# A graph network's sheaf pass: TensorE sums messages last in a step, and the transposed one-hot is made a step ahead

## The chip, the cores and the metric

One core of a Trainium2 chip runs one program. The metric is device time in microseconds (us), from the start to the end of one execution. TensorE (PE in the rows), VectorE (DVE), ScalarE (ACT), GpSimd (POOL) and SyncE (SP) each run their own instruction list in order and meet at semaphores.

## What is computed

The reference stacks four graph layers on 12,500 nodes with 64 features and 212,500 edges that are sorted by destination: two SAGE convolutions, a sheaf Laplacian, a linear edge layer and a GIN layer. The change concerns the sheaf layer:

```python
xt = einsum over W1, W2 of x                    # 4 x 16 per node
xi, xj = xf[col], xf[row]                       # rows of destination and source
Fve = householder(mlp(cat(xi, xj)))             # 64+64 -> 16 -> relu -> 6 -> 4x4 orthogonal
Fue = householder(mlp(cat(xj, xi)))
msg = einsum('eka,ekb,ebh->eah', Fve, Fue, xjr) * dis[col] * dis[row]
agg = segment_sum(msg, col)
lap = elu(agg); out = (1 + tanh(eps)) * xr - lap
```

## The kernel before

The edges are cut into 208 groups of 1,024 (8 tiles of 128), 8 groups to an octet, 26 octets. Since destinations are sorted, each group's destinations lie in a window of 128 nodes whose start stands in winI, and the position of an edge in that window in rel (and, turned to rows, in the table tab_rel). A segment sum is a matrix product of messages with a one-hot matrix of the positions, added into acc at the window's start. There are five passes over the edges (SAGE0, SAGE1, SHEAF, LINEAR, GIN). In each, GpSimd gathers source rows, eight indirect transfers a group (L861), into a ring of four buffers (ringS 0 and 1, and the memory of srcI and dstI).

The sheaf pass is a software pipeline written out by hand in `skewed_octets` (L408). Step c of it works on four groups at once: the hidden layer of group c (hid), the vectors of group c-1 (vec), the messages of c-2 (mes) and the sums of c-3 (add). What each engine does in step c, in its order:

- SyncE (`sheaf_inputs`, L819, `hidden_inputs`, L721) waits until the positions of the group before were spread, loads 2 KB of positions of group c into relrow (L725; relrow and oneT lie in the tile that the rows call shared), reads the window's start and, once the products of group c-2 are done, loads the window's 128 rows into pqwin (L729). At two places of an octet it reloads gather indices (L718), and in the octets with node rows it loads old rows (L610) and stores new ones, `store_h3` (L612, transfer at L587).
- GpSimd waits for the message of group c-4 (`msg_ready`, L892), whose buffer it takes, and gathers.
- TensorE (`step`, L1507): spreads the positions of group c over 128 partitions (two products onesB x relrow into psC), then the parameters of c-1 (`parameters`, L1261, three products into psD, on hreT), then the sums of c-3 (32 products of msg and rest4 with onehot into psA), then the transposed products of c (24 small ones of pqwin with oneT and two of qp, into preT, which is part of psD).
- ScalarE (`step`, L1131): makes the transposed one-hot of group c (Abs at L1137 on psC, Relu at L1139, into oneT), copies qp (a helper, L912), waits for the sums of c-3, makes the one-hot of c-1 (nrel at L1145, eight Abs at L1148), the hidden layer's relu of c (`hidden`, L946, on preT into hreT), the one-hot's relu (L1155), the copies of the parameters of c (L951 to 957) and the square roots of the norms of c-1 (L961).
- VectorE (`sheaf`, L1724): vectors of c-1 and messages of c-2 interleaved. Near the end it adds the sums of c-3 into acc, for which it first loads the window's start from winI (`window_start`, L2164), and ends with the last product of the message (tile rest), which raises `msg_ready`.

Between VectorE's copies and ScalarE's order two waits matter to the steps below. ScalarE's wait ahead of the one-hot is for the group two before in the same buffer:

```python
if vec:
    h = vec.h
    act.wait_ge(summed[h], vec.summed(SHEAF))
```

and TensorE's wait ahead of the transposed products is

```python
held(pe, pe_turns, (qp_ready, hid.nth(NCH + 1)), (oneT_ready, hid.nth(1)),
     (pq_in[h], hid.scaled(64, 16 * (hid.c // 2 + 1))))
```

From the fourth octet on, finished node rows (512 at a time) go through beside the groups, at fixed places of an octet: `front` and `back` of each engine (staging, transposes, elu with an exponential, layer norm, store), for 23 octets.

Of the kernel before, what the change touches and what calls it, by code (L numbers as in the profile page):

```python
# [6 lines left out]
I32 = mybir.dt.int32  # L7
# [4 lines left out]
P = 128  # L12
UT = 8
# [3 lines left out]
OCT = 8  # L17
LEAD = 3
C = 64
# [44 lines left out]
def gnn_kernel(nc, x, src, dst, edge_attr_16, W_l0, W_r0, b_l0, W_l1, W_r1, b_l1, W_out, b_out,  # L64
# [19 lines left out]
    with ctx:  # L84
# [8 lines left out]
        def dram(name, shape):  # L93
# [31 lines left out]
                 for h in range(2)]  # L125
        winI = sb("winI", [P, NG], I32)
        acc = sb("acc", [P, NPAD])
# [389 lines left out]
        def _(sp):  # L517
# [189 lines left out]
            def sorted_():  # L707
                B = fast

                def refill(k, e):  # L710
# [5 lines left out]
                    for r in range(4):  # L716
                        held(sp, sp_turns, (landed[r], e.landed_by(k, r, e.s // 4)))
                    sp.dma_start(ixS[half_][:, :], tab_src[:, bass.ds(column, 4 * UT)])\  # L718
                        .then_inc(index_ready[half_], 16)

                def hidden_inputs(e):  # L721

                    held(sp, sp_turns, (rel_spread, e.nth(1)))
                    rows_ = tab_rel[bass.ds(e.scaled(OCT * UT, e.c * UT), UT), :]
                    sp.dma_start(relrow, rows_.rearrange("(o t) p -> o (t p)", o=1)).then_inc(rel_in, 16)  # L725
                    start = sp.value_load(winI[0:1, bass.ds(e.index(), 1)], min_val=0, max_val=N - P)
# [92 lines left out]
                def sheaf_inputs(e):  # L819
# [3 lines left out]
                    if e.s == 4:  # L823
                        refill(SHEAF, e)

                skewed_octets(sp, sheaf_inputs, lambda: None,
                              lambda s, j: load_xr(j, B) if s == 5 else None,
# [82 lines left out]
        def _(act):  # L910
# [193 lines left out]
            def sorted_():  # L1104
# [24 lines left out]
                ac = Chain(act, act_chain, start)  # L1129

                def step(hid, vec):  # L1131
                    if hid:

                        n = hid.nth(NCH + 1)
                        act.wait_ge(rel_spread, hid.nth(2))
                        act.wait_ge(preT_ready, hid.nth(NCH))
                        ac.add(nc.scalar.activation(oneT, psC[:, :], ACT.Abs, bias=negp[:, :]))  # L1137
                        ac.wait()
                        nc.scalar.activation(oneT, oneT, ACT.Relu, bias=1.0, scale=-1.0).then_inc(oneT_ready, 1)  # L1139
                        held(act, act_turns, (landed[hid.r], hid.landed(SHEAF)))  # L1140
                        copy(qp[:, :, :], ring[hid.r][:, :, C:C + 2 * H]).then_inc(qp_ready, 1)
# [9 lines left out]
                    if hid:  # L1151
                        hidden(n)
                    if vec:
                        ac.wait()
                        nc.scalar.activation(onehot[h][:, :, :], onehot[h][:, :, :], ACT.Relu, bias=1.0,  # L1155
                                             scale=-1.0).then_inc(onehot_ready[h], 1)
# [14 lines left out]
                def back(s, j):  # L1171
                    if s == 1:
                        keep_h3(j, mixA)

                act.wait_ge(stored, stores(B, SHEAF, NCH))
                skewed_octets(act, lambda e: step(e, e.before(1) if e.c else None),
                              lambda: step(None, Group(0, NG - 1)), front, back,
# [31 lines left out]
        def _(pe):  # L1209
# [257 lines left out]
            def sorted_():  # L1467
# [37 lines left out]
                pe.wait_ge(node["loop_T_copied"], at("loop_T_copied", 2, NCH - 1))  # L1505

                def step(hid, vec, add):  # L1507
                    if hid:
                        held(pe, pe_turns, (rel_in, hid.scaled(16 * OCT, 16 * (hid.c + 1))))
                        for t in range(2):  # L1510
                            last = mm(psC[:, t * 512:(t + 1) * 512], onesB[:, :], relrow[:, t * 512:(t + 1) * 512])
                        last.then_inc(rel_spread, 1)
                    if vec:
                        held(pe, pe_turns, (par_read, vec.nth(1 + NCH)))
                        parameters(vec.nth(NCH + 1))
                    if add:
                        held(pe, pe_turns, (msg_ready[add.h], add.pairs(3)))
                        held(pe, pe_turns, (added[1 - add.h], add.scaled(4, (add.c + 1) // 2 + 1 + NPAIR * SHEAF)))
                        held(pe, pe_turns, (onehot_ready[add.h], add.pairs(1 + NPAIR * SHEAF)), (added[add.h], add.summed(SHEAF)))
                        for n, lhs in enumerate((msg[add.h], rest4[add.h])):  # L1520
                            for u in range(UT):
                                last = mm(sums[0][0:C, :], lhs[:, u, :], onehot[add.h][:, u, :], start=(n + u == 0),
                                          stop=(n == 1 and u == UT - 1))
                        last.then_inc(summed[add.h], 1)
                    if hid:
# [3 lines left out]
                        for t in range(2):  # L1529
                            for q in range(4):  # L1530
                                u = t * 4 + q
                                for part in range(3):
# [4 lines left out]
                                      start=False)  # L1537
                        last.then_inc(preT_ready, 1)

                def trail():  # L1540
                    step(None, Group(0, NG - 1), Group(0, NG - 3))
                    step(None, None, Group(0, NG - 2))
                    step(None, None, Group(0, NG - 1))

                skewed_octets(pe, lambda e: step(e, e.before(1) if e.c else None, e.before(3) if e.c > 2 else None), trail,
                              lambda s, j: mix3(j, B) if s == 4 else None,
# [23 lines left out]
        def _(dve):  # L1570
# [16 lines left out]
            v.memset(dstI[:, g0:NG * UT], PAD_DST).then_inc(padded, 1)  # L1587
            v.memset(X[:, nfull:NB, :], 0.0).then_inc(padded, 1)
            v.memset(narrow[C:C + 1, :], 0.0).then_inc(cleared, 1)
            v.memset(w2bd[:, :], 0.0).then_inc(cleared, 1)  # L1590
# [62 lines left out]
            def windows_start():  # L1653
                dve.wait_ge(win_summed, 1)
                ch.add(v.tensor_scalar(winF, psA[:, 0:NG], float(N - P), None, ALU.min))
                ch.wait()
                v.tensor_copy(winI[:, :], winF)
                tt(by_group(relF), by_group(dstF), along(winF, 2, UT), ALU.subtract).then_inc(rel_ready, 1)
# [497 lines left out]
            def sorted_():  # L2156
# [7 lines left out]
                def window_start(e):  # L2164
                    return dve.value_load(winI[0:1, bass.ds(e.index(), 1)], min_val=0, max_val=N - P)  # L2165

# [61 lines left out]
                def front(s, j):  # L2228
# [6 lines left out]
                    if s == 7:  # L2235
                        norm_rows(3, j, B)

                def step(vec, mes, add_):
# [12 lines left out]
                def trail():  # L2251
                    step(Group(0, NG - 1), Group(0, NG - 2), Group(0, NG - 3))
# [3 lines left out]
                skewed_octets(dve, lambda e: step(*(e.before(n) if e.c >= n else None for n in (1, 2, 3))), trail,  # L2256
                              front, lambda s, j: None,
# [47 lines left out]
```

## Time and profile before

| what | us |
|---|---|
| median of 3 runs | 10,899.2 |
| lowest and highest run | 10,898.38 and 10,900.62 |
| the profiled execution's own time | 10,899.94 |
| its span, first to last instruction | 10,898.1 |

The profile is of one execution. Its pages list busy time by engine, groups of instructions by source line (a line can be that of a helper: L1211 is every matrix product, L1575 every two-operand instruction of VectorE, L912 every copy of ScalarE, so tiles tell which is meant), who waited for whom, and the instructions in order of time. TensorE's ends are modelled. The granted clock is TensorE's, as a share of 2.4 GHz; it is either 0.5 or 1 at a time.

### The profile page before, as it was taken

Reading aid. Unit: us, or ns where it says so; the run is one execution under the profiler, and the core shown is the slowest. Engines: PE = TensorE matmul, PEld = TensorE weight load, DVE = VectorE, ACT = ScalarE, POOL = GpSimd, SP = SyncE. Lnnn points to the kernel's source line nnn. Section 1 sums busy time; section 2 is a strip of 40 time slices with the busy share of each in tenths; the row PEclk is TensorE's granted clock in tenths of the full one; section 3 lists DMA queues with packets and bytes.
Section 4 is the critical chain, followed back from the end, with each engine's and each line's share of the span. In section 5 each row is a group of like instructions: output and inputs, shape, how many; then the busy total and the mean of one; then the engine's idle time right before and its main releaser. Section 6 shows DMA issues by size and latency. Waiting matters only on the chain.

```text
span 10898.1 us, 169011 instructions
## 1 busy us (share of the span) xinstructions
PE 6063.0 (56%) x33212; PEld 5077.9 (47%) x33212; DVE 4546.7 (42%) x11039; ACT 2102.0 (19%) x5704; POOL 7772.3 (71%) x8227
## 2 busy tenths in 40 slices
PE   3555555535555555877777775344444455555556
PEld 2444444434444544666666664333333333333334
DVE  4444444413333333888888885122222222222222
ACT  1000000000000001666666663000000001111111
POOL 4777777677777775766666665777777767777775
PEclk8666666656666665888888886555655556656655
DMA  4111111122222221211111111111111111111111
GB/s 53 30 32 30 31 31 31 29 53 59 60 59 60 59 60 42 43 41 41 41 41 41 41 41 29 29 29 29 29 30 29 29 30 34 35 34 34 34 35 38
DMA packets 600927, 424.95 MB, mean 39 GB/s; under 512 B 425325, under 2 KB 468401, under 8 KB 600193
## 3 DMA queue, kind: packets, MB, share of 16 engines
q0 software_dynamic: 262912, 350.68, 15.2%
q1 hardware_dynamic: 324273, 64.68, 3.1%
q14 instruction: 698, 5.72, 0.2%
q10 hardware_dynamic: 13008, 3.28, 0.2%
q8 instruction: 36, 0.59, 0.0%
HBM read 386.43 MB, written 31.54 MB: 38 GB/s over the span
## 4 chain that ended last, share of the span: by engine, by line
POOL 51%; issue 24%; DVE 10%; PE 9%; ACT 3%; DVEq 1%; DMA 1%; POOLq 0%; SPq 0%; ACTq 0%
POOL ringS L861 26%; POOL srcI L861 12%; POOL dstI L861 12%; PE psA L1211 7%; ACT onehot L1148 2%; PE psD L1211 1%; DVE prod L1575 1%; PE psB L1211 1%; DVEq L2165 1%; DVE psB L1575 1%; DVE onehot L1575 1%; DVE work L1575 1%; DVE vecs L1575 1%; DVE vecA L1575 1%; DVE psB L1753 1%
## 5 line engine op out<-in xcount | busy, mean ns | idle before, releaser
L861 POOL DMA_INDIRECT ringS<-tab_h,ixS x3328 | 3143.1, 944 | 1254.6 <-issue 1033.1
L1575 DVE TENSOR_TENSOR acc<-acc,psA 64x128 f32 (+2 forms) x1040 | 293.8, 282 | 4136.2 <-PE psA L1211 4020.5
L1211 PE MATMUL psA<-onehot,msg 128*64 128x128 f32 x6656 | 1425.2, 404 | 1056.0 <-DVE onehot L1575 733.9
L1211 PE MATMUL psA<-onehot,ringS 128*65 128x128 f32 (+2 forms) x4992 | 1114.0, 415 | 1586.8 <-DVE onehot L1575 858.3
L861 POOL DMA_INDIRECT srcI<-tab_h,ixS x1664 | 1571.7, 945 | 507.4 <-issue 506.8
L1211 PEld LDWEIGHTS psA<-onehot,msg 128*64 128x64 f32 x6656 | 1285.3, 216 | 1312.6 <-issue 1310.7
L861 POOL DMA_INDIRECT dstI<-tab_h,ixS x1560 | 1473.4, 944 | 475.7 <-issue 475.4
L1211 PEld LDWEIGHTS psA<-onehot,ringS 128*65 128x65 f32 (+2 forms) x4992 | 1023.0, 257 | 1655.1 <-issue 1655.0
L1575 DVE TENSOR_TENSOR onehot<-psD,rel 128x1024 f32<-128x1024 f32 x832 | 1015.2, 1220 | 249.9 <-issue 249.9
L861 POOL DMA_INDIRECT ringS<-tab_sheaf,ixS x832 | 791.7, 952 | 459.0 <-issue 238.8
L1211 PE MATMUL psA<-onehot,srcI 128*65 128x128 f32 (+2 forms) x2496 | 559.2, 417 | 766.1 <-DVE onehot L1575 538.7
L1211 PE MATMUL psA<-onehot,dstI 128*65 128x128 f32 (+2 forms) x2340 | 527.8, 417 | 757.7 <-DVE onehot L1575 469.5
L1211 PEld LDWEIGHTS psA<-onehot,srcI 128*65 128x65 f32 (+2 forms) x2496 | 513.3, 259 | 804.2 <-issue 804.2
L1211 PEld LDWEIGHTS psA<-onehot,dstI 128*65 128x65 f32 (+2 forms) x2340 | 478.6, 256 | 797.4 <-issue 797.4
L912 ACT ACTIVATE stH<-hT 64x512 f32 (+3 forms) x75 | 47.2, 629 | 3362.9 <-DVE acc L1575 3362.9
L861 POOL DMA_INDIRECT srcI<-tab_sheaf,ixS x416 | 394.5, 948 | 233.1 <-issue 140.8
L1575 DVE TENSOR_TENSOR work<-psD,shared 128x1024 bf16<-128x1024 f32 x416 | 489.9, 1219 | 118.1 <-issue 118.1
L1148 ACT ACTIVATE onehot<-iotaB,nrel 128x128 f32<-128x128 bf16 x1664 | 508.6, 388 | 6.8
L861 POOL DMA_INDIRECT dstI<-tab_sheaf,ixS x416 | 396.1, 952 | 129.1 <-issue 125.3
L1211 PE MATMUL psA<-onehot,rest 128*64 128x128 f32 x3328 | 479.8, 307 | 0.0
L1211 PEld LDWEIGHTS psA<-onehot,rest 128*64 128x64 f32 x3328 | 467.9, 164 | 0.0
L1211 PE MATMUL psC<-webd,hreT 128*128 128x512 f32 x416 | 319.7, 860 | 95.2 <-ACT hreT L912 95.2
(253 smaller groups left out, 8252.3 us busy)
## 6 DMA issues: line engine op xcount, KB each, us to landing
side<-tab_h SPq DMA_DIRECT2D x9984, 0.2 KB
ringS<-tab_h,ixS POOLq DMA_INDIRECT x3328
side<-tab_h SPq DMA_DIRECT2D x3328, 0.5 KB
srcI<-tab_h,ixS POOLq DMA_INDIRECT x1664
dstI<-tab_h,ixS POOLq DMA_INDIRECT x1560
ringS<-tab_sheaf,ixS POOLq DMA_INDIRECT x832
attr<-in_edge_attr SPq DMA_DIRECT2D x207, 64.0 KB
srcI<-tab_sheaf,ixS POOLq DMA_INDIRECT x416
```

The lines of the kernel that those rows point to most:

```text
L861: pool.indirect_dma_start(slot, None, table[:, :], bass.IndirectOffsetOnAxis(ap=index, axis=0))\
L912: return nc.scalar.activation(out_, in_, ACT.Copy)
L1148: last = nc.scalar.activation(onehot[h][:, u, :], iotaB[:, :], ACT.Abs, bias=nrel[h][:, u:u + 1])
L1211: return nc.tensor.matmul(out_, lhsT, rhs, start=start, stop=stop)
L1575: return v.tensor_tensor(out_, a, b, op)
L1753: ch.add(v.reciprocal(inverse, sc[2][:, 0:S, :]))
L2165: return dve.value_load(winI[0:1, bass.ds(e.index(), 1)], min_val=0, max_val=N - P)
```

## The change

Five engines' lists are edited, for the sheaf pass only:

- TensorE: in step c the sums of c-3 move behind the transposed products of c. The spread of positions moves from the start of step c to behind the transposed products of step c-1, that is, group c+1 is spread in step c; group 0 is spread ahead of the loop.
- ScalarE: Abs and Relu of the transposed one-hot move from the start of step c to behind the hidden layer's relu of step c-1; group 0's ahead of the loop.
- SyncE: positions are loaded under the same count of spreads as before, which now is reached a step earlier; one more load follows the last group.
- VectorE: window starts are loaded eight at a time at the first step of an octet, in place of one in each step. winI is longer by 8 and shifted by 3, and cleared at the start.

```diff
@@ SyncE
+                def relative(e, first):
+                    held(sp, sp_turns, (rel_spread, e.nth(1)))
+                    rows_ = tab_rel[bass.ds(first, UT), :]
+                    sp.dma_start(relrow, rows_.rearrange("(o t) p -> o (t p)", o=1)).then_inc(rel_in, 16)
+
                 def hidden_inputs(e):
...
+                    relative(e, e.scaled(OCT * UT, e.c * UT))
+                    start = sp.value_load(winI[0:1, bass.ds(e.nth(SKEW), 1)], min_val=0, max_val=N - P)
@@ ScalarE
+                def transposed_one_hot(e):
+
+                    act.wait_ge(rel_spread, e.nth(2))
+                    ac.add(nc.scalar.activation(oneT, psC[:, :], ACT.Abs, bias=negp[:, :]))
+                    ac.wait()
+                    nc.scalar.activation(oneT, oneT, ACT.Relu, bias=1.0, scale=-1.0).then_inc(oneT_ready, 1)
+
                 def step(hid, vec):
                     if hid:
 
                         n = hid.nth(NCH + 1)
-                        act.wait_ge(rel_spread, hid.nth(2))
-                        act.wait_ge(preT_ready, hid.nth(NCH))
-                        ac.add(nc.scalar.activation(oneT, psC[:, :], ACT.Abs, bias=negp[:, :]))
-                        ac.wait()
-                        nc.scalar.activation(oneT, oneT, ACT.Relu, bias=1.0, scale=-1.0).then_inc(oneT_ready, 1)
+                        held(act, act_turns, (preT_ready, hid.nth(NCH)))
                         held(act, act_turns, (landed[hid.r], hid.landed(SHEAF)))
                         copy(qp[:, :, :], ring[hid.r][:, :, C:C + 2 * H]).then_inc(qp_ready, 1)
...
                     if hid:
                         hidden(n)
+                        transposed_one_hot(hid.before(-1))
@@ TensorE
+                def spread_rel(e):
+                    held(pe, pe_turns, (rel_in, e.scaled(16 * OCT, 16 * (e.c + 1))))
+                    for t in range(2):
+                        last = mm(psC[:, t * 512:(t + 1) * 512], onesB[:, :], relrow[:, t * 512:(t + 1) * 512])
+                    last.then_inc(rel_spread, 1)
+
                 def step(hid, vec, add):
-                    if hid:
-                        held(pe, pe_turns, (rel_in, hid.scaled(16 * OCT, 16 * (hid.c + 1))))
-                        for t in range(2):
-                            last = mm(psC[:, t * 512:(t + 1) * 512], onesB[:, :], relrow[:, t * 512:(t + 1) * 512])
-                        last.then_inc(rel_spread, 1)
                     if vec:
                         held(pe, pe_turns, (par_read, vec.nth(1 + NCH)))
                         parameters(vec.nth(NCH + 1))
-                    if add:
...
                     if hid:
...
                         last.then_inc(preT_ready, 1)
+                        spread_rel(hid.before(-1))
+                    if add:
...
+                        last.then_inc(summed[add.h], 1)
@@ VectorE
+                def window_starts(e):
+                    _, begins[:] = nc.values_load_multi_w_load_instructions(winI[0:1, bass.ds(e.nth(0), OCT)],
+                                                                            engines=[dve.engine], min_val=0, max_val=N - P)
+
                 def step(vec, mes, add_):
                     def adding():
-                        add(SHEAF, add_, window_start(add_))
+                        add(SHEAF, add_, begins[(add_.c + SKEW) % OCT])
...
+                def visit(e):
+                    if e.s == 0:
+                        window_starts(e)
+                    step(*(e.before(n) if e.c >= n else None for n in (1, 2, 3)))
```

## Rows read from the trace of the kernel before

**Rows 1.** Window table, sheaf pass: busy us (instructions) by engine, clock, DMA

```profile
4339.80:6679.00 2339.20, 1763.06 (x14290) 1494.06 (x14290) 2003.54 (x6584) 1571.20 (x4505) 1573.60 (x1655) 0.80 0.20 41
```

**Rows 2.** Tile rest: instructions, ns min/median/max, first and last start us

```profile
L1575 DVE TENSOR_TENSOR rest<-psB,ringS x104: 671/672/681, 4364.5 to 6659.2; 128x512 f32<-128x512 f32 x104
...
L1575 DVE TENSOR_TENSOR rest<-psB,dstI x52: 671/672/675, 4395.4 to 6678.3; 128x512 f32<-128x512 f32 x52
```

**Rows 3.** Groups, GpSimd, sheaf pass: busy us, mean ns, idle us, releasers

```profile
L861 POOL DMA_INDIRECT ringS<-tab_sheaf,ixS x823 | 783.0, 951 | 369.3 <-issue 236.3 <-DVE rest L1575 133.0
L861 POOL DMA_INDIRECT dstI<-tab_sheaf,ixS x416 | 396.1, 952 | 129.1 <-issue 125.3 <-DVE rest L1575 3.8
L861 POOL DMA_INDIRECT srcI<-tab_sheaf,ixS x416 | 394.5, 948 | 233.1 <-issue 140.8 <-DVE rest L1575 92.3
```

**Rows 4.** Timeline, TensorE, two steps: start, length us, instruction, idle before

```profile
5407.02 3.47 PE L1211 MATMUL psA<-onehot,msg 128*64 128x128 f32 x16 [2.11 <-DVE rest L1575]
5410.33 1.91 PE L1211 MATMUL psA<-onehot,rest 128*64 128x128 f32 x16
...
5415.47 0.43 PE L1211 MATMUL psD<-narrow,ones 1*128 1x96 f32 x2 [0.82 <-ACT hreT L946]
...
5422.03 0.37 PE L1211 MATMUL psD<-shared,pqwin 128*32 128x128 bf16 x12
...
5423.48 0.60 PE L1211 MATMUL psC<-shared,onesB 1*128 1x512 bf16 x2
```

**Rows 5.** Timeline, ScalarE, the same stretch

```profile
5412.61 2.44 ACT L1148 ACTIVATE onehot<-iotaB,nrel 128x128 f32<-128x128 bf16 x8
5414.96 0.36 ACT L946 ACTIVATE hreT<-psD 128x256 f32<-128x256 f32 x1
5415.23 1.04 ACT L1155 ACTIVATE onehot<-onehot 128x1024 f32<-128x1024 f32 x1
5416.51 0.38 ACT L912 ACTIVATE vecs<-psD 128x32 f32<-128x32 f32 x3 [0.24 <-PE psD L1211]
...
5417.14 0.60 ACT L912 ACTIVATE hT<-psB 64x512 f32 x1
5417.62 1.12 ACT L1137 ACTIVATE shared<-psC,negp 128x1024 bf16<-128x1024 f32 x1
5418.77 1.06 ACT L1139 ACTIVATE shared<-shared 128x1024 bf16<-128x1024 bf16 x1
5419.73 0.40 ACT L912 ACTIVATE qp<-srcI 128x256 f32<-128x256 f32 x1
```

**Rows 6.** Timeline, VectorE, the same stretch

```profile
5415.01 0.28 DVE L1575 TENSOR_TENSOR acc<-acc,psA 64x128 f32 x1 [0.58 <-issue]
...
5417.20 0.28 DVE L1575 TENSOR_TENSOR psB<-psD,par 128x32 f32<-128x32 f32 x2 [0.98 <-ACT par L912]
...
5426.20 0.67 DVE L1575 TENSOR_TENSOR rest<-psB,ringS 128x512 f32<-128x512 f32 x1
```

**Rows 7.** Timeline, all engines, the pass's first step

```profile
4341.97 0.40 ACT L912 ACTIVATE qp<-ringS 128x256 f32<-128x256 f32 x1
...
4342.51 0.62 PE L1211 MATMUL psD<-shared,pqwin 128*32 128x128 bf16 x12 [2.74 <-ACT qp L912]
...
4344.98 1.03 PE L1211 MATMUL psC<-shared,onesB 1*128 1x512 bf16 x2
```

**Rows 8.** Timeline, TensorE, sums behind products without a gap

```profile
5326.48 1.96 PE L1211 MATMUL psA<-onehot,msg 128*64 128x128 f32 x16
5328.28 1.91 PE L1211 MATMUL psA<-onehot,rest 128*64 128x128 f32 x16
```

**Rows 9.** Groups, ScalarE, sheaf pass: table loads

```profile
L1007 ACT ACT_TABLE_LOAD x23 | 29.5, 1283 | 0.4
L961 ACT ACT_TABLE_LOAD x23 | 29.5, 1283 | 0.4
```

**Rows 10.** Waits of SyncE's queue, sheaf pass: us in total, times, longest

```profile
SPq L366 <- DVE dstI L1889: 308.3, 23, 25.9
```

More of the change, by code:

```diff
@@ L125, in gnn_kernel @@
                  for h in range(2)]
-        winI = sb("winI", [P, NG], I32)
+        SKEW = 3
+        winI = sb("winI", [P, NG + OCT], I32)
         acc = sb("acc", [P, NPAD])
@@ L1175, in sorted_ @@
                 act.wait_ge(stored, stores(B, SHEAF, NCH))
+                transposed_one_hot(Group(0, 0))
                 skewed_octets(act, lambda e: step(e, e.before(1) if e.c else None),
@@ L1515, in step @@
                         parameters(vec.nth(NCH + 1))
-                    if add:
[L1517 to L1524, printed above, removed]
                     if hid:
@@ L1538, in step @@
                         last.then_inc(preT_ready, 1)
+                        spread_rel(hid.before(-1))
+                    if add:
+                        held(pe, pe_turns, (msg_ready[add.h], add.pairs(3)))
+                        held(pe, pe_turns, (added[1 - add.h], add.scaled(4, (add.c + 1) // 2 + 1 + NPAIR * SHEAF)))
+                        held(pe, pe_turns, (onehot_ready[add.h], add.pairs(1 + NPAIR * SHEAF)), (added[add.h], add.summed(SHEAF)))
+                        for n, lhs in enumerate((msg[add.h], rest4[add.h])):
+                            for u in range(UT):
+                                last = mm(sums[0][0:C, :], lhs[:, u, :], onehot[add.h][:, u, :], start=(n + u == 0),
+                                          stop=(n == 1 and u == UT - 1))
+                        last.then_inc(summed[add.h], 1)
                 def trail():
@@ L1543, in trail @@
                     step(None, None, Group(0, NG - 1))
+                spread_rel(Group(0, 0))
                 skewed_octets(pe, lambda e: step(e, e.before(1) if e.c else None, e.before(3) if e.c > 2 else None), trail,
@@ L1588, in _ @@
             v.memset(X[:, nfull:NB, :], 0.0).then_inc(padded, 1)
+            v.memset(winI[:, :], 0)
             v.memset(narrow[C:C + 1, :], 0.0).then_inc(cleared, 1)
@@ L1656, in windows_start @@
                 ch.wait()
-                v.tensor_copy(winI[:, :], winF)
+                v.tensor_copy(winI[:, SKEW:SKEW + NG], winF)
                 tt(by_group(relF), by_group(dstF), along(winF, 2, UT), ALU.subtract).then_inc(rel_ready, 1)
@@ L2164, in window_start @@
                 def window_start(e):
-                    return dve.value_load(winI[0:1, bass.ds(e.index(), 1)], min_val=0, max_val=N - P)
+                    return dve.value_load(winI[0:1, bass.ds(e.nth(SKEW), 1)], min_val=0, max_val=N - P)
                 def one_hot(k, e):
@@ L2236, in front @@
                         norm_rows(3, j, B)
+                begins = []
+                def window_starts(e):
+                    _, begins[:] = nc.values_load_multi_w_load_instructions(winI[0:1, bass.ds(e.nth(0), OCT)],
+                                                                            engines=[dve.engine], min_val=0, max_val=N - P)
                 def step(vec, mes, add_):
                     def adding():
-                        add(SHEAF, add_, window_start(add_))
+                        add(SHEAF, add_, begins[(add_.c + SKEW) % OCT])
                     if add_ and not mes:
@@ L2254, in trail @@
                     step(None, None, Group(0, NG - 1))
-                skewed_octets(dve, lambda e: step(*(e.before(n) if e.c >= n else None for n in (1, 2, 3))), trail,
+                skewed_octets(dve, visit, trail,
                               front, lambda s, j: None,
```

7 lines of the change are left out of this document (2 added, 5 removed).

## The prediction

> **What bounds the kernel now.** The change touches the sheaf pass alone, so the window table of that pass comes first [rows 1]: 2339.2 us, VectorE busy 2003.5 of them (86%), the other engines some 1570 to 1760, TensorE's granted clock 0.80. No engine is full. The second view gives the pace: the last product of a group's message (tile rest) is written first at 4364.5 and last at 6678.3 us [rows 2], so 207 steps take 2313.8 us, 11.18 us each. The third shows GpSimd's gathers [rows 3]: eight a group, 0.95 us each and 236.3 us of issue over 823 (0.29), 10.0 us a group, and in the whole pass only 133.0 + 92.3 + 3.8 = 229.1 us of waiting for VectorE's messages. Gathers and messages are nearly in balance.
>
> The timelines of one step tell what VectorE waits for. TensorE waits 2.11 us for a message and sums it from 5407.02 to 10.33 + 1.91 = 5412.24, 5.22 us [rows 4]. ScalarE waits for those sums, since the one-hot buffer is shared, starts the one-hot's eight Abs at 5412.61, the hidden layer's relu at 5414.96, and after TensorE's parameter products (5415.47) the copies of the parameters at 5416.51 [rows 4, 5]. VectorE begins its next step with them at 5417.20 and reaches its last product at 5426.20, 9.00 us later [rows 6]. Message, sums, one-hot, relu, parameters, one VectorE step: that chain spans two steps, and from the sums' start at 5407.02 to the end of that product at 5426.87 it takes 19.9 us, so it allows some 10 us a step. What keeps it there is overlap: while TensorE sums for 5.2 us, ScalarE makes the transposed one-hot (Abs, Relu) and copies qp.
>
> **The change part by part.** The order inside each engine is the program's, so I follow the waits. On TensorE a step becomes: parameters of c-1, transposed products of c (they wait for qp of c), spread of c+1, sums of c-3. On ScalarE: qp of c, wait for the sums of c-3, one-hot Abs of c-1, relu of c (needs the transposed products), Abs and Relu of c+1, one-hot relu, parameter copies of c, norms. Now TensorE's sums stand behind qp of the same step; ScalarE's one-hot, hidden relu and parameter copies stand behind the sums; and the next qp stands behind the copies. The two engines hand work to each other in turn, and only the parameter products still run beside ScalarE. One turn, start to start:
>
> - Hidden relu to Abs 0.27 (as to the one-hot relu, 5414.96 to 15.23), Abs to Relu 1.15, Relu to the one-hot relu 0.96 (as Relu to qp) [rows 5]; the one-hot relu itself between 1.04, its length, and 1.28, where it waited for TensorE [rows 5]: I take 1.04, since TensorE's products (some 1.5 us after the relu) are long done. 3.42 us, where the copies came 1.55 after the relu before.
> - Copies and norms to the next instruction, 5416.51 to 17.14: 0.63 [rows 5].
> - qp to the first transposed product, 4341.97 to 42.51: 0.54; the transposed products before the spread: 2.47 at the lower clock (4342.51 to 44.98) [rows 7], 1.45 at the upper one (5422.03 to 23.48) [rows 4]; the spread 0.60 [rows 4].
> - The sums: 5.22 after an idle stretch [rows 4], 3.71 (5326.48 to 28.28 + 1.91) behind products that left no gap [rows 8].
> - Sums to one-hot Abs, 5412.24 to 12.61: 0.37; Abs to hidden relu 2.35 [rows 4, 5].
>
> The terms that do not depend on the clock make 3.42 + 0.63 + 0.54 + 0.60 + 0.37 + 2.35 = 7.91 us. All slow: 7.91 + 2.47 + 5.22 = 15.60. All fast: 7.91 + 1.45 + 3.71 = 13.07. In one turn TensorE stands still twice, about 3.2 us from the sums to the parameter products (0.37 + 2.35 + 0.5) and about 3 us until qp; before, sums behind a 2.11 us gap ran their first half slowly (3.47 against 1.91 us) [rows 4]. So I take the transposed products slow. The sums then start inside a burst that has run 3 us: I take the middle of 3.71 and 5.22, 4.47. A step is 14.85 us.
>
> Work on node rows sits on ScalarE between norms and the next qp, so it adds to the turn in 23 octets: two table loads of 1.28 [rows 9] and three single instructions of about 0.60 (the hT copy's row [rows 5]), 4.4 us, 101 us in all. Sum: 207 x 14.85 + 101 = 3175 us against 2313.8, that is +861. The profiled execution took 10,899.9 us around a span of 10,898.1; its median is 0.7 lower, so 11,760 us.
>
> What costs nothing, and its cover: VectorE loads window starts once an octet rather than each step, which saves about 0.58 us of idle time a step [rows 6]; but its 9.0 us, begun 0.69 after the copies, stand in a turn of 14.85, so neither the saving nor eight values loaded at once shows (without that cover the saving is worth at most 0.58 x 208 = 121 us, the bound on the other side is the same sum lost). Gathers need 10.0 us and start when the message four groups older is done, two turns less VectorE's step ahead of the qp that wants them, some 20 us; their wait grows, and nobody waits for it. The message is ready long before TensorE reaches its sums; VectorE's add waits for the sums near the end of its step, about when they end. The extra spread, load, Abs and Relu behind the last group and the memset of winI are single instructions.
>
> SyncE's queue is the unclear part. The load of positions must now be there a step earlier, and once an octet it stands behind the store of h3, for which that queue waits 308.3 us in 23 waits, 13.4 each [rows 10]. The least is 0, the most 13.4 an octet, 308 us. The store's release hangs on ScalarE's std in the step before, which comes about 0.65 us after its copies, while the spread is wanted 3.8 us after them (0.63 + 0.54 + 2.47 and the std): I take 0, and keep 308 for the range.
>
> **The clock, row and rule.** The rows show both levels, 2.4 GHz in [rows 8] and 1.2 GHz for the first half of the sums in [rows 4]. The change puts transposed products, spread and sums side by side. The Trainium skill (Perfetto Trace Analysis, section Matmul Optimizations) says that TensorE scales its power with use and wants matmuls issued back to back in batches. By that rule the joined burst would run at the upper level and a step would take 13.07 us; the trace before agrees only where no gap comes first.
>
> **The rivals.**
> 1. The burst keeps the upper clock: 207 x 13.07 + 101 - 2313.8 = +493, 11,390 us. For it: the burst without a gap [rows 8]. Against it: two gaps of about 3 us in every turn, in a trace where half a batch behind a gap of 2.11 us was slow [rows 4]. Chance 0.17.
> 2. Faster. The sums leave the chain from message to parameters, and the two-step chain gets shorter by them, so that gathers bind at 10.0 us a group. It decides at ScalarE's wait for the sums ahead of the one-hot: if that wait is met before qp is copied, the turn falls below 10 us. Its price is all of GpSimd's waiting, 229.1 us [rows 3]: 10,671 us. For it: TensorE's wait for messages [rows 4]. Against: the wait names the sums of the same step, which follow that qp. Chance 0.08.
> 3. SyncE's queue puts the whole wait for the store on the chain: 11,760 + 308 = 12,068 us. Chance 0.08.
> 4. Nothing moves, should ScalarE's added and TensorE's shortened stretch offset each other: 0.02. That the change does not do what it says needs a reordering by an engine, of which no row shows any.
>
> **How the numbers follow.** The forecast has the remaining 0.65, its own range 13.9 to 15.6 us a step, 11,560 to 11,920. The range of 8 in 10 takes in rival 1 and a third of SyncE's bound on top of the slow end: 11,370 to 12,020. A measurement of this kernel tells about 0.2% (22 us) from no change. Faster 0.08, same 0.02, slower 0.90.
>
> **What would show it.** In the changed trace: the hidden relu every 13 to 15.6 us; ScalarE idle ahead of nrel for the transposed products, spread and sums together, 6 to 8.3 us, in nearly each step; TensorE waiting for qp, no longer for the message; Abs and Relu between hidden relu and one-hot relu, copies about 3.4 us after the relu; GpSimd idle 4 us or more a group; TensorE's clock below 0.80; VectorE without its idle time ahead of acc but waiting for the copies. Wrong would be: sums that start before the transposed products, a step near 10 us with gathers back to back, or steps that wait for the load of positions.

## The result, and the profile of the changed kernel

The changed kernel takes 12,176.4 us (median of 4 runs, 12,174.9 to 12,181.5) against 10,898.8 for the kernel before on the same chip: 1.1173 times as long, 95% interval [1.1158, 1.1189], or 1,278 us more. The forecast was 861 us more; the result lies 156 us above the end of the range.

The sheaf pass in one window, columns as in [rows 1]:

```profile
4339.80:7957.00 3617.20, 2334.66 (x14287) 1876.06 (x14280) 2010.47 (x6584) 1531.45 (x4504) 1568.02 (x1653) 0.61 0.11 26
```

and the tile rest in the same window, as in [rows 2]:

```profile
L1586 DVE TENSOR_TENSOR rest<-psB,ringS x104: 671/672/681, 4363.1 to 7931.1; 128x512 f32<-128x512 f32 x104
...
L1586 DVE TENSOR_TENSOR rest<-psB,dstI x52: 672/672/676, 4409.8 to 7956.6; 128x512 f32<-128x512 f32 x52
```

From 4363.1 to 7956.6 the 207 steps take 3593.5 us, 1,279.7 more than before: the whole difference of the two kernels is in this pass. VectorE, ScalarE and GpSimd have as much work as before to within 3%. TensorE has the same number of products, but they fill 2334.7 us where it was 1763.1, at a mean granted clock of 0.61 where it was 0.80. So two things are to be told apart: engines that wait for each other, and products that have become longer.

One turn of a plain step, on TensorE (columns as in [rows 4]):

```profile
6484.96 0.54 PE L1219 MATMUL psD<-shared,pqwin 128*32 128x128 bf16 x12 [2.38 <-ACT qp L915]
...
6487.34 1.03 PE L1219 MATMUL psC<-shared,onesB 1*128 1x512 bf16 x2
6488.30 3.67 PE L1219 MATMUL psA<-onehot,msg 128*64 128x128 f32 x16
6491.77 2.75 PE L1219 MATMUL psA<-onehot,rest 128*64 128x128 f32 x16
6497.74 0.71 PE L1219 MATMUL psD<-narrow,ones 1*128 1x96 f32 x2 [3.22 <-ACT hreT L949]
```

on ScalarE (as in [rows 5]):

```profile
6480.34 0.36 ACT L949 ACTIVATE hreT<-psD 128x256 f32<-128x256 f32 x1
6480.60 1.10 ACT L1137 ACTIVATE shared<-psC,negp 128x1024 bf16<-128x1024 f32 x1
6481.73 1.06 ACT L1139 ACTIVATE shared<-shared 128x1024 bf16<-128x1024 bf16 x1
6482.70 1.04 ACT L1162 ACTIVATE onehot<-onehot 128x1024 f32<-128x1024 f32 x1
6483.64 0.35 ACT L915 ACTIVATE vecs<-psD 128x32 f32<-128x32 f32 x3
...
6484.27 0.45 ACT L915 ACTIVATE qp<-ringS 128x256 f32<-128x256 f32 x1
6494.64 0.21 ACT L1151 ACTIVATE nrel<-rel 128x8 f32 x1 [9.93 <-PE psA L1219]
6494.89 2.44 ACT L1154 ACTIVATE onehot<-iotaB,nrel 128x128 f32<-128x128 bf16 x8
6497.24 0.36 ACT L949 ACTIVATE hreT<-psD 128x256 f32<-128x256 f32 x1
```

and on VectorE (as in [rows 6]):

```profile
6484.30 0.28 DVE L1586 TENSOR_TENSOR psB<-psD,par 128x32 f32<-128x32 f32 x2 [5.24 <-ACT par L915]
...
6494.65 0.28 DVE L1586 TENSOR_TENSOR acc<-acc,psA 64x128 f32 x1 [2.40 <-PE psA L1219]
```

Read them as one loop: hidden relu at 6480.34, one-hots, parameter copies, qp at 6484.27; only then can TensorE start the transposed products (it was idle 2.38 us for qp), spread, and sums, which end at 6491.77 + 2.75 = 6494.52; all that time ScalarE stands idle, 9.93 us, for the sums; then comes the one-hot, and the next hidden relu at 6497.24. The turn is 16.90 us, and on these two engines nothing in it runs beside anything else but the parameter products. VectorE begins with the copies and now waits at both its ends; in the whole pass TensorE waits for it once (12.2 us) and ScalarE once (7.3 us), so its late start does not set the pace.

The waits of the whole pass (us in total, times, longest), first from the list of all engines:

```profile
ACT nrel L1151 <- PE psA L1219: 2046.8, 206, 10.8
...
PE psD L1219 <- ACT qp L915: 622.7, 207, 5.3
```

from TensorE's own list:

```profile
PE psC L1219 <- DMA shared<-tab_rel: 7.6, 22, 0.4
```

and from that of SyncE's queue:

```profile
SPq L367 <- DVE dstI L1901: 691.1, 23, 32.7
```

The wait for the sums comes in 206 of 208 steps, all but the pass's first two. The load of positions, which stands behind the store in SyncE's queue, delays the spread by 7.6 us in the whole pass, although that queue itself now waits 691.1 us where it was 308.3 [rows 10]. GpSimd, whose own list is not edited, waits longer for messages, 794.5 + 462.7 + 272.8 = 1,530.0 us where it was 229.1 [rows 3], and that is a consequence: ScalarE's qp waits for a gather in three steps of the pass, 2.2 + 2.2 + 1.3 = 5.7 us in all.

### The profile page after: what moved, and what is told of

Read it like the earlier page. It is cut to its first block, busy times and chain, and to the rows that moved or that the text cites. A ratio compares the mean times of both kernels' runs of the same rounds, so it can differ in the third digit from the quotient of the medians.

```text
span 12173.0 us, 168117 instructions
## 1 busy us (share of the span) xinstructions
PE 6643.3 (55%) x33214; PEld 5463.3 (45%) x33214; DVE 4554.3 (37%) x11040; ACT 2065.0 (17%) x5706; POOL 7770.9 (64%) x8227
## 4 chain that ended last, share of the span: by engine, by line
POOL 38%; PE 25%; issue 19%; ACT 9%; DVE 6%; DVEq 1%; DMA 1%; ACTq 0%; SPq 0%; POOLq 0%
POOL ringS L864 19%; PE psA L1219 17%; POOL srcI L864 9%; POOL dstI L864 9%; PE psD L1219 5%; ACT onehot L1154 4%; DVE work L1586 2%; PE psC L1219 2%; DVE onehot L1586 2%; ACT shared L1137 2%; PE psB L1219 1%; DVEq L2177 1%; ACT vecs L915 1%; ACT qp L915 0%; ACT hreT L949 0%
## 5 line engine op out<-in xcount | busy, mean ns | idle before, releaser
L1219 PE MATMUL psA<-onehot,msg 128*64 128x128 f32 x6656 | 1504.2, 420 | 756.5 <-DVE onehot L1586 742.7
L1219 PEld LDWEIGHTS psA<-onehot,msg 128*64 128x64 f32 x6656 | 1349.7, 225 | 1171.5 <-issue 1171.4
L864 POOL DMA_INDIRECT ringS<-tab_sheaf,ixS x832 | 790.1, 950 | 1098.3 <-DVE rest L1586 794.5
L864 POOL DMA_INDIRECT srcI<-tab_sheaf,ixS x416 | 395.3, 950 | 600.3 <-DVE rest L1586 462.7
L864 POOL DMA_INDIRECT dstI<-tab_sheaf,ixS x416 | 393.5, 946 | 384.1 <-DVE rest L1586 272.8
L1219 PE MATMUL psA<-onehot,rest 128*64 128x128 f32 x3328 | 566.7, 343 | 0.0
L1219 PE MATMUL psD<-shared,pqwin 128*32 128x128 bf16 x4992 | 221.5, 304 | 625.4 <-ACT qp L915 625.4
L1219 PEld LDWEIGHTS psA<-onehot,rest 128*64 128x64 f32 x3328 | 559.8, 188 | 0.0
```

What stands on the lines that cost most here:

```text
L864: pool.indirect_dma_start(slot, None, table[:, :], bass.IndirectOffsetOnAxis(ap=index, axis=0))\
L1219: return nc.tensor.matmul(out_, lhsT, rhs, start=start, stop=stop)
```

## The experiments

The theory after the result, A: the sums behind qp make a serial turn of TensorE and ScalarE, and the gaps in that turn keep TensorE at its lower clock level, so that the sums take 6.2 us and not 3.7. Against it stood: the transposed one-hot's place behind the hidden relu is what costs; the products are slow for another reason than the clock; VectorE's late start sets the pace. All times are medians; the ratio is to the kernel before on the same chip.

**1. The sums back ahead of the transposed products**, the rest of the change kept (TensorE's step):

```diff
                     if vec:
...
                         parameters(vec.nth(NCH + 1))
+                    if add:
...
+                        last.then_inc(summed[add.h], 1)
                     if hid:
...
                         spread_rel(hid.before(-1))
-                    if add:
...
-                        last.then_inc(summed[add.h], 1)
```

> The changed kernel with TensorE's sums of c-3 put back ahead of the transposed products of c; the spread, ScalarE's one-hot a step ahead and VectorE's loads stay as changed. Theory A (the turn between TensorE and ScalarE is serial because the sums stand behind qp): the sums overlap qp again, the two-step chain of before is back, longer by the 1.9 us that Abs and Relu now put between hidden relu and copies and shorter by 0.5 us of window loads: 10.7 to 11.1 us a plain step, 10,950 to 11,100 us in all. Rival B (ScalarE's order is what costs): the step stays near 16.9 us, over 11,800 us.

Measured: 11,029.8 us, 1.0120 [1.0103, 1.0137]. One edit takes back 1,147 of the 1,278 us, and the total lies in A's span. The timeline of its TensorE in one step:

```profile
5480.91 1.96 PE L1219 MATMUL psA<-onehot,msg 128*64 128x128 f32 x16
5482.70 1.91 PE L1219 MATMUL psA<-onehot,rest 128*64 128x128 f32 x16
```

and of its ScalarE:

```profile
5483.87 0.42 ACT L915 ACTIVATE qp<-srcI 128x256 f32<-128x256 f32 x1
5484.74 0.21 ACT L1151 ACTIVATE nrel<-rel 128x8 f32 x1 [0.44 <-PE psA L1219]
```

The sums run from 5480.91 while ScalarE makes its one-hots and copies, and the wait for them is 0.44 us here: the overlap is back. In this step the sums take 3.70 us; over the pass they take 1061.2 us, 5.13 a step, at a granted clock of 0.78.

**2. ScalarE's transposed one-hot under the sums**: Abs and Relu of c+1 behind qp, where ScalarE is idle anyway:

```diff
                         copy(qp[:, :, :], ring[hid.r][:, :, C:C + 2 * H]).then_inc(qp_ready, 1)
+                        act.wait_ge(preT_ready, n)
+                        transposed_one_hot(hid.before(-1))
...
                         hidden(n)
-                        transposed_one_hot(hid.before(-1))
```

> The changed kernel with ScalarE's Abs and Relu of the transposed one-hot moved once more, from behind the hidden relu of c to behind qp of c, where ScalarE waits for the sums; TensorE as changed. Theory A: the serial turn loses just these 2.1 us, 16.9 to 14.8 us a step, about 11,740 us. Rival B (ScalarE's order is the cause): most of the loss goes, under 11,300 us. Rival C (a resource that the sums share sets the pace, not the chain): the time stays within 100 us of 12,176.

Measured: 11,830.2 us, 1.0854 [1.0836, 1.0873], 346 us less than the changed kernel. The sign and the kind are A's, and both rivals' spans are missed; 435 was expected, from 2.1 us a step. A part of the shortfall is in ScalarE's timeline of two steps: the parameter products had been hidden by Abs, Relu and the one-hot's relu, and now only by the last:

```profile
6484.30 0.37 ACT L915 ACTIVATE vecs<-psD 128x32 f32<-128x32 f32 x3 [0.96 <-PE psD L1220]
...
6498.87 0.37 ACT L915 ACTIVATE vecs<-psD 128x32 f32<-128x32 f32 x3 [0.24 <-PE psD L1220]
```

**3. Idle products in TensorE's two gaps**: 24 behind the parameter products and 24 behind the sums, into a part of the accumulator that nothing reads at that time. The signal that lets ScalarE read the transposed products (preT_ready) moves behind the second lot:

```diff
+                def fill(n):
+                    for _ in range(n):
+                        last = mm(preT_free, ident[:, 0:C], ident[:, :])
+                    return last
...
                         parameters(vec.nth(NCH + 1))
+                        fill(24)
...
-                        last.then_inc(preT_ready, 1)
...
                         last.then_inc(summed[add.h], 1)
+                    if hid:
+                        fill(24).then_inc(preT_ready, 1)
```

> The changed kernel with 24 idle products of the identity behind the parameter products and 24 behind the sums, into columns that nobody reads; the release of the transposed products moves behind the second lot. Theory A with the clock (the sums took 6.2 us since TensorE stood still before them): TensorE stays at 2.4 GHz, granted clock over 0.9, sums 3.7 us, transposed products and spread about 2 us, the turn 13.1 to 13.9 us, 11,390 to 11,560 us in spite of the added work. Rival D (the sums are slow for another reason, such as VectorE's use of the same memory while they run): the sums stay near 6.2 us and the added products only lengthen the turn, over 12,200 us.

Measured: 12,322.8 us, 1.1305 [1.1286, 1.1324]. The forecast of the total fell: I had sized the lots too long. TensorE's timeline in one step:

```profile
6474.57 5.45 PE L1219 MATMUL psD<-ident 128*64 128x128 f32 x48
...
6481.40 0.60 PE L1219 MATMUL psC<-shared,onesB 1*128 1x512 bf16 x2
6481.93 1.96 PE L1219 MATMUL psA<-onehot,msg 128*64 128x128 f32 x16
6483.73 1.91 PE L1219 MATMUL psA<-onehot,rest 128*64 128x128 f32 x16
6485.48 5.40 PE L1219 MATMUL psD<-ident 128*64 128x128 f32 x48
```

Each lot lasts 5.4 us in a gap of 2.4 or 3.2, so it stands in the way itself; ScalarE's hidden relu waits 2.46 us for the moved signal in this step. But in the same order of work, with the same data and VectorE beside them, the sums take 3.71 us (6481.93 to 6483.73 + 1.91) and the spread 0.53 to the sums, at a granted clock of 1.00 from 6472 to 6492; in the changed kernel's turn above it is 0.55 from 6484.96 to 6494.52. That settles what made them long in the changed kernel: the clock.

**4. The hidden relu ahead of the wait for the sums**, to break the turn on ScalarE: qp, hidden relu of c, Abs and Relu of c+1, copies, and only then the wait for the sums and the one-hot:

```diff
                         copy(qp[:, :, :], ring[hid.r][:, :, C:C + 2 * H]).then_inc(qp_ready, 1)
+                        hidden(n)
+                        transposed_one_hot(hid.before(-1))
+                        held(act, act_turns, (sides_taken, hid.nth(NCH + 1)))
+                        parameters(n, hid.h, parP, 2 * UT)
                     if vec:
                         h = vec.h
                         act.wait_ge(summed[h], vec.summed(SHEAF))
...
-                    if hid:
-                        hidden(n)
-                        transposed_one_hot(hid.before(-1))
...
-                    if hid:
-                        held(act, act_turns, (sides_taken, hid.nth(NCH + 1)))
-                        parameters(n, hid.h, parP, 2 * UT)
...
```

> The changed kernel with ScalarE's order changed: qp of c, hidden relu of c, Abs and Relu of c+1, parameter copies of c, and only then the wait for the sums of c-3 with the one-hot of c-1 and the norms. Theory A: nothing of the hidden layer waits for the sums any more on ScalarE, so the turn is broken and gathers bind: 10.0 us a plain step and 10,670 to 10,800 us. Rival E (TensorE's order alone keeps the turn, as the parameter products follow the sums): 10,850 us or more, with steps of 11 us and above.

Measured: 11,908.7 us, 1.0928 [1.0909, 1.0946]: far off A's span; the reasoning failed, and rival E's span holds. The timeline of its ScalarE:

```profile
6486.41 1.06 ACT L1139 ACTIVATE shared<-shared 128x1024 bf16<-128x1024 bf16 x1
6492.34 0.38 ACT L915 ACTIVATE vecs<-psD 128x32 f32<-128x32 f32 x3 [4.86 <-PE psD L1215]
```

and of its TensorE:

```profile
6488.63 2.71 PE L1215 MATMUL psA<-onehot,rest 128*64 128x128 f32 x16
6491.27 0.46 PE L1215 MATMUL psD<-narrow,ones 1*128 1x96 f32 x2
...
6498.94 0.53 PE L1215 MATMUL psD<-shared,pqwin 128*32 128x128 bf16 x12 [6.64 <-ACT qp L915]
```

The copies wait for the parameter products, and those stand behind the sums on TensorE (6491.27, right as the sums end). The wait moved from the one-hot to the copies; the turn is closed by TensorE's order, not by ScalarE's wait alone.

**5 and 6. Lots that fit the gaps**: 10 idle products behind the parameters and 12 behind the sums; then the 10 alone.

```diff
-                        fill(24)
+                        fill(10)
...
-                        fill(24).then_inc(preT_ready, 1)
+                        fill(12).then_inc(preT_ready, 1)
```

> The changed kernel with idle identity products of TensorE into a part of the accumulator that nothing reads: 10 behind the parameter products and 12 behind the sums, each about 0.225 us, so that a lot (2.25 and 2.7 us) fits the engine's idle time there (2.38 and 3.2 us). Theory A (the turn is the serial chain, and its sums, transposed products and spread are long because the granted clock is at 1.2 GHz where the engine works in short bursts): sums 3.7 us, transposed products 1.45, spread 0.53, turn 13.0 to 13.8 us, total 11,390 to 11,550. Rival B (so few fillers leave the clock where it is): each lot takes about 5 us or more, and the total is 12,176 or above. Rival C (the clock comes up, but VectorE's rows become late and take the place): clock above 0.8 in the pass, total above 11,800.

> The changed kernel with only the 10 idle products behind the parameter products, none behind the sums. Theory A, the gap ahead of the transposed products alone brings the clock down: 11,400 to 11,600, as with both lots. Theory A', the gap behind the sums also counts (3.2 us in which ScalarE makes the relative rows and the one-hot's last relu and VectorE reads): transposed products 1.45 us but sums above 4.5, or nothing changes: 11,800 to 12,250.

Measured: 11,562.0 us, 1.0605 [1.0589, 1.0621], and 11,561.0 us, 1.0607 [1.0591, 1.0623]: more products, and 614 and 615 us less than the changed kernel. The first is 12 us above its expected span, the second inside that for one gap alone. The window of the pass with both lots:

```profile
4339.80:7350.00 3010.20, 2619.48 (x23444) 2286.07 (x23444) 1997.90 (x6584) 1536.95 (x4507) 1568.01 (x1655) 0.93 0.16 33
```

and with the ten alone:

```profile
4339.80:7343.00 3003.20, 2294.18 (x18453) 1957.42 (x18452) 1997.83 (x6584) 1534.96 (x4507) 1565.56 (x1656) 0.85 0.15 32
```

The granted clock is 0.93 and 0.85 where it was 0.61. The second lot brings the clock up further and the time not at all; why was not settled. Run 6 moves no signal, and its sums take 806.9 us in the pass, 3.90 a step, so the clock's part does not hang on run 3's moved signal. With both lots, a turn that runs wholly at the upper level can be read off, first on TensorE's timeline:

```profile
6487.54 1.96 PE L1219 MATMUL psA<-onehot,msg 128*64 128x128 f32 x16
6489.34 1.91 PE L1219 MATMUL psA<-onehot,rest 128*64 128x128 f32 x16
...
6503.61 3.67 PE L1219 MATMUL psA<-onehot,msg 128*64 128x128 f32 x16
6507.08 2.00 PE L1219 MATMUL psA<-onehot,rest 128*64 128x128 f32 x16
```

then on ScalarE's:

```profile
6480.86 0.36 ACT L949 ACTIVATE hreT<-psD 128x256 f32<-128x256 f32 x1
...
6493.97 0.36 ACT L949 ACTIVATE hreT<-psD 128x256 f32<-128x256 f32 x1
...
6498.05 1.28 ACT L1010 ACT_TABLE_LOAD   x1
```

Hidden relu to hidden relu is 13.11 us; the prediction's turn with everything at the upper level was 13.07. In the next turn node rows with a table load come in, TensorE is idle longer ahead of qp, and the sums start at the lower level again (3.67). Starts like this one keep run 5's clock below 1.

**7. VectorE's window starts alone**: the kernel before, with eight starts loaded once an octet.

```diff
+                def window_starts(e):
...
-                        add(SHEAF, add_, window_start(add_))
+                        add(SHEAF, add_, begins[(add_.c + SKEW) % OCT])
```

> The kernel before with one part of the change alone: VectorE loads the octet's eight window starts at once, and not one ahead of each addition. Theory A (that load costs 0.5 us of VectorE's row once a step, in a loop of two steps between VectorE and TensorE): 50 to 100 us less, 10,800 to 10,850. Rival (VectorE has slack there, or the load of eight at once costs as much): within 22 us of 10,899. Rival (the eight loads stand in the way at the octet's start): up to 50 us more.

Measured: 10,895.7 us (11 runs), 0.9997 [0.9988, 1.0006]. No difference: theory A of that run fell, its first rival holds.

**8. A version that might beat both**: run 7, with two of the eight Abs of the one-hot behind the hidden relu.

```diff
-                        for u in range(UT):
+                        for u in range(6):
+                            nc.scalar.activation(onehot[h][:, u, :], iotaB[:, :], ACT.Abs, bias=nrel[h][:, u:u + 1])
+                    if hid:
+                        hidden(n)
+                    if vec:
+                        for u in range(6, UT):
...
-                    if hid:
-                        hidden(n)
```

> The kernel of e7 with two of the eight Abs of the messages' one-hot moved behind the hidden relu on ScalarE, so that the relu starts some 0.5 us earlier. Theory A (hidden relu, parameter products and VectorE's row are the chain of the kernel before, and the one-hot has slack): a further 20 to 60 us less than e7, 10,750 to 10,830; the gathers' own pace (10.0 us a step) sets a floor at 10,670. Rival (the one-hot becomes late for the sums): 0 to 100 us more than e7.

Measured: 10,862.1 us, 0.9966 [0.9954, 0.9978]: 34 us less than run 7, as expected of it, and the fastest kernel here; the total stays above the expected span, since run 7 had brought nothing.

**9. The spread a group ahead alone**, the rest as before the change: the edits of `spread_rel` and `relative`, nothing else.

> The kernel before with one part alone: TensorE spreads the next group's positions behind the transposed products; ScalarE still makes the transposed one-hot at the head of its step, and the sums keep their place. Theory A (the 131 us by which the run with the sums first is above the kernel before come from ScalarE's 2.1 us of Abs and relu between the hidden relu and the copies): 10,860 to 10,920. Rival (the spread itself, moved into TensorE's step ahead of what the next step needs, is the cause): 10,980 to 11,040.

Measured: 10,918.3 us against 10,918.6, 1.0000 [0.9991, 1.0009]. The spread's place costs nothing in the kernel before.

**10. The one-hot split four and four**: run 8 with `range(4)` in place of `range(6)`.

> The kernel with eight window starts loaded at once and the one-hot's Abs split four and four around the hidden relu, where the run before had six and two. Theory A (each Abs moved behind the relu brings the chain forward by 0.3 us until the gathers bind, and they bind in most steps of the split of six and two, where GpSimd waits 0.3 us): 10,840 to 10,865. Rival (the one-hot becomes late for the sums): 10,870 to 10,950.

Measured: 10,894.2 us against 10,918.6, 0.9979 [0.9970, 0.9988]. The two more Abs behind the relu win nothing over run 8. The time is in the rival's span, also when the ratio is laid on the 10,898.6 of run 8's chip (10,876). Its reason does not show: in the list of TensorE's waits in the pass none is for the one-hot, and those for messages are 428.9 us where run 8 has 410.5. What takes back the gain stays open.

**11 and 12. Both repairs of the changed kernel**: the transposed one-hot under the sums (as in 2) and idle products behind the parameters, six and then eight of them.

```diff
                         parameters(vec.nth(NCH + 1))
+                        fill(6)
```

> The changed kernel with both repairs: ScalarE's transposed one-hot under the sums (behind qp) and six idle products of TensorE behind the parameter products. Theory A (clock and one-hot are two separate terms of the turn, which stays serial): 12,176 - 346 - (400 to 615) = 11,215 to 11,430. Rival (one of the two already removed what the other removes): 11,500 to 11,600. Rival (with both, the turn is short enough for the gathers to bind): below 11,000.

> The changed kernel with the transposed one-hot under the sums and eight idle products behind the parameter products, where the run before had six. Theory A (with six the stretch stays partly at 1.2 GHz: transposed products 2.16 us a step and sums 4.59 on average, against 1.61 and 3.96 with ten in the run without the one-hot's move; eight bring both back to about 1.6 and 4.0): 1.2 us a step, 11,563 - 250 = 11,300 to 11,450. Rival (the two repairs save the same time, since the rest of the turn and the octet's refill steps set the pace): 11,530 to 11,600, with the transposed products short.

Measured: 11,562.9 us, 1.0593 [1.0577, 1.0610], and 11,462.7 us, 1.0511 [1.0494, 1.0529]. The two repairs don't add: with six the total is that of run 6. With eight, and no other edit, it falls by 80 to 100 us (the chips differ, 10,918.6 and 10,899.2 us for the kernel before) and the pass's clock rises. The window of the pass with six:

```profile
4339.80:7350.00 3010.20, 2261.30 (x16842) 1831.52 (x16842) 2017.92 (x6614) 1590.53 (x4519) 1575.24 (x1661) 0.77 0.15 32
```

and with eight:

```profile
4339.80:7250.00 2910.20, 2216.46 (x17607) 1842.16 (x17606) 2006.72 (x6582) 1580.10 (x4504) 1562.01 (x1652) 0.82 0.16 33
```

So part of what was missing was the clock. 12 lies 13 us above its span; against run 6 it gains 98 us where 346 would have made the repairs independent. A part of the other 248 us is the lot itself, on TensorE's timeline of 12:

```profile
6487.23 2.61 PE L1220 MATMUL psD<-ident 128*64 128x128 f32 x16
6489.76 0.53 PE L1220 MATMUL psD<-shared,pqwin 128*32 128x128 bf16 x12
```

With Abs and Relu gone from between hidden relu and copies, ScalarE starts qp at 6487.97, but the transposed products come only behind the lot, 1.79 us later, where it was 0.69 in the changed kernel. In the whole pass TensorE waits for qp 18 times, 9.3 us, where it was 207 times. Over all steps of the two traces the distance from qp to the transposed products averages 1.81 us here and 1.16 in run 6: 0.65 x 207 = 135 us. The remainder stays open.

## Why the prediction was wrong

The side and the serial turn came as forecast, the size did not. What bears most on that is the products into psA over the whole pass (columns as in [rows 1], for these products alone), first before, then in the changed kernel:

```profile
4339.80:6679.00 2339.20, 1121.42 (x6624) 1076.46 (x6624) 629.08 (x1039) 0.80 0.20 41
4339.80:7957.00 3617.20, 1281.13 (x6624) 1231.17 (x6624) 629.86 (x1039) 0.61 0.11 26
```

and, in the kernel before, the sums of the step ahead of [rows 8], both halves long:

```profile
5315.98 3.65 PE L1211 MATMUL psA<-onehot,msg 128*64 128x128 f32 x16 [2.70 <-DVE rest L1575]
5319.42 2.90 PE L1211 MATMUL psA<-onehot,rest 128*64 128x128 f32 x16
```

Point by point:

- **The serial turn** is there, with the waits that were named. Sums last in the step account for 1,147 of the 1,278 us (run 1).
- **The failing step is the term for the sums**: "the middle of 3.71 and 5.22, 4.47". They take 6.22 us, above even the end that I had taken for slow. 5.22 came from [rows 4], where the first half was long (3.47) and the second short (1.91); I took that for the worst case of a batch behind a gap. In the changed kernel the second half is long too (2.75). In the kernel before, the sums already took 1121.42 us in 207 steps, 5.42 on average, and 6.34 in the batch shown above; in the changed kernel they take 1281.13, 6.19 on average. So the one row that stood for the slow end lay below the average of its own pass, and the reason for going below it, a start inside a burst, did not hold: right behind the spread, without a gap, the sums of the changed kernel still begin at the lower level (3.67). The 1.75 us a step by which they exceed 4.47 make 207 x 1.75 = 362 us of the 417 that were missing, and put the result outside the range.
- **The spread has the same fault in small**: 0.60 was its row at the upper level, while the transposed products beside it were taken at the lower one. Measured from spread to sums 0.96, 207 x 0.36 = 75 us.
- The other terms, predicted and measured: hidden relu to one-hot relu 0.27 + 1.15 + 0.96, measured 0.26 + 1.13 + 0.97; one-hot relu 1.04, measured 0.94; copies to qp 0.63, 0.63; qp to transposed products 0.54, 0.69; these 2.47, 2.38; sums to one-hot 0.37, 0.37; one-hot to hidden relu 2.35, 2.35. Together these are 0.06 us a step below the sum. Node rows: 3593.5 - 207 x 16.90 = 95 us, predicted 101; this is by difference, with one plain turn standing for all 207, so it is no confirmation of that term.
- **Rival 1**, the burst that keeps the upper clock, did not come: the granted clock is 0.61 in the pass, and 0.55 from 6484.96 to 6494.52, where transposed products, spread and sums run without a gap. It had its turn right, 13.07 against 13.11 in run 5 where the gaps are filled, but not its condition. The Trainium skill (Perfetto Trace Analysis, section Matmul Optimizations) wants products back to back in batches; the trace does not bear out what the prediction read from that, a joined batch at the upper level. The Trainium skill (TensorE: Matmul & The Clock Gate, section HAM oscillation — how this bites in real kernels) tells of a kernel in which a wait for transfers stands ahead of every short batch, and each batch starts at the lower clock again. The waits here are for ScalarE; the trace agrees in kind, as the transposed products behind their wait take 2.38 us (6484.96 to 6487.34) where [rows 4] has 1.45.
- **Rival 2**, faster: refuted. What it needed, a met wait ahead of the one-hot, occurs in 2 of 208 steps, the pass's first two, where no sums of this pass are due yet.
- **Rival 3**, the store in SyncE's queue: 7.6 us on TensorE, not 308.
- **Taken at nothing**: window starts once an octet (run 7, 3 us, inside the interval), and the spread's place (run 9, none). Of the 131 us that remain in run 1, these two leave ScalarE's Abs and Relu between hidden relu and copies as the cause; that is by difference, not by a run of its own.

How the 1,278 us divide between the order of the waits and the clock stays open. Filling one gap (run 6) takes 615 us off, net of what the lot costs, but it brings the clock to 0.85, above the 0.80 of the kernel before, and the sums to 3.90 us a step where they took 5.42 before; so the 615 are not the clock's share of the loss. And putting the sums back (run 1) brings the clock to 0.78 along with the overlap. Shown is that the order makes the gaps, and that filling a gap raises the clock and shortens the products.

## What to carry to other kernels

Before a batch is moved behind a wait of its own step, close the loop: if its result releases what the next such wait needs, two engines work in turn, and every instruction on either counts in full. Where such a turn leaves TensorE idle twice, take the length of its products from the whole pass and not from one step, and give the range an end with all of them at the lower clock level, also those late in the batch. A few idle products that fit a gap tell in one run whether the clock is part of a loss; the time that they bring is net of what they cost.

## What was not expected of the hardware

Work that nobody needs made the kernel faster: ten idle products a step, 2,080 in all, took 615 us off. And the same ten products last differently: on the timeline of run 6's TensorE (a product shows as two rows) a lot took 4.06 us in one step and 3.47 in the next:

```profile
6490.64 4.06 PE L1219 MATMUL psD<-ident 128*64 128x128 f32 x20
...
6507.05 3.47 PE L1219 MATMUL psD<-ident 128*64 128x128 f32 x20
```

and on that of run 5's 2.40:

```profile
6482.30 2.40 PE L1219 MATMUL psD<-ident 128*64 128x128 f32 x20
```

so a lot that is sized at the upper level must also fit its gap at the lower one.
